# Setup and first attention without a meeting between them, and 64-key values as two full products

## The diff under test

The meeting between setup and first attention goes, and later meetings are numbered from 0. SyncE no longer waits for the parameters: it issues them behind the tokens and goes on to the first step; `ident` is now the first load of all. GpSimd's parameter work moves to step 2 (`prepare_later`), VectorE waits for the parameters ahead of its first residual addition, and the two bias products with their drains move to the end of the phase. TensorE's `VO` products move into step -3 behind its key products, in four PSUM banks, and VectorE drains them there. Some buffers move so that the setup's operands and the first tiles do not overlap: `wvT`, `wo0` and `w_k0` lie in `probsT`, `pkvT` and `probs`. VectorE splits `w_k0` after the tables instead of ahead of them.

In the attentions with 64 keys, ScalarE writes the transposed tokens that feed the values twice side by side (`yT`, or `cT` in the cross-attentions), and the value projection is one product of 128 stationary columns for each sequence instead of two of 64. Queries and keys read one of the two copies.

```diff
@@ -247,7 +247,7 @@
             return v
 
         loads = [(cols[:, :], a["cols"]), (rows[:, :, :], a["rows"].partition_broadcast(P)),
-                 (ident[:, :], a["ident"]), (token_mask[:, :], a["token_mask"]),
+                 (token_mask[:, :], a["token_mask"]),
                  (w_l0ff1[:, :], a["l0_W1"]), (w_l0ff2[:, :, :], a["l0_W2"]),
                  (w_l1ff1[:, :], a["l1_W1"]), (w_l1ff2[:, :, :], a["l1_W2"]),
                  (w_l2[:, :, :], a["l2_W"]), (w_router[:, :], a["router"]), (before_tok[:, :], a["before_tok"]),
@@ -300,16 +300,16 @@
 
 
 
-        wvT = carve((H, P), 0)[0:DK]
-        wo0 = carve((H, P))[0:DK]
-        wr = carve((H, DK))
+        wvT, wo0 = probsT[0:DK], pkvT[0:DK]
+        w_k0 = probs[:, 0:H * DK // KL].rearrange("p j k -> p (j k)")
+        wr = carve((H, DK), 2 * H * KL)
         peT = carve((KL,))
-        w_k0 = carve((H * DK,))
+        taken[0] = 2 * H * KL + H * P
         bias_gap = carve((H // 2,))
         gap_wide = carve((H // 2, P))
         content_bias = sb("content_bias", [P, H // 2])
         position_bias = sb("position_bias", [P, H // 2])
-        l0_loads = {"rel": [(wr, a["l0_Wr"]), (peT, a["peT"]), (content_bias[:, :], a["l0_cb"]),
+        l0_loads = {"rel": [(ident[:, :], a["ident"]), (wr, a["l0_Wr"]), (peT, a["peT"]), (content_bias[:, :], a["l0_cb"]),
                             (position_bias[:, :], a["l0_pb"])],
                     "qk": [(w_k0, a["l0_Wk"]), (w_q0[:, :], a["l0_Wq"])],
                     "vo": [(wvT, a["l0_WvT"]), (wo0, a["l0_Wo"])]}
@@ -359,8 +359,6 @@
                 load_tokens(t, t)
             for dst, src in loads:
                 e.dma_start(dst, src).then_inc(sem("params_loaded"), 16)
-            e.wait_ge(sem("params_loaded"), 16 * len(loads))
-            meet(e, 0)
 
             def step(k, u, has):
...
@@ -388,15 +386,17 @@
         def l0_pool(e, c):
             e.memset(half_power[:, :], -0.5)
             e.memset(zeros[:, :], 0.0)
-            e.wait_ge(sem("params_loaded"), 16 * len(loads))
-            e.tensor_copy(ident_16[:, :], ident[:, :])
-            e.tensor_copy(bv_wide[:, 0], col("sa_bv").to_broadcast([P, P]))
-            e.tensor_copy(bv_wide[:, 1], col("ca_bv").to_broadcast([P, P])).then_inc(sem("bases"), 1)
-            e.tensor_tensor(bases[:, 0], row("ln11_b"), row("ca1_bo"), ALU.add)
-            meet(e, 0)
-            e.memset(blank[:, :, 0:D], 0.0)
-            e.memset(blank[:, :, D + 1:ROW], 0.0)
-            e.tensor_copy(blank[:, :, D:D + 1].bitcast(U32), ids[:, 2 * NT:].unsqueeze(2)).then_inc(sem("blank_ready"), 1)
+            e.wait_ge(sem("l0_table_drained"), 6)
+
+            def prepare_later():
+                e.wait_ge(sem("params_loaded"), 16 * len(loads))
+                e.tensor_copy(ident_16[:, :], ident[:, :])
+                e.tensor_copy(bv_wide[:, 0], col("sa_bv").to_broadcast([P, P]))
+                e.tensor_copy(bv_wide[:, 1], col("ca_bv").to_broadcast([P, P])).then_inc(sem("bases"), 1)
+                e.tensor_tensor(bases[:, 0], row("ln11_b"), row("ca1_bo"), ALU.add)
+                e.memset(blank[:, :, 0:D], 0.0)
+                e.memset(blank[:, :, D + 1:ROW], 0.0)
+                e.tensor_copy(blank[:, :, D:D + 1].bitcast(U32), ids[:, 2 * NT:].unsqueeze(2)).then_inc(sem("blank_ready"), 1)
 
             def fetch_expert(k):
                 e.dma_start(e_raw[:, :], a["e_W"][bass.ds(k, 1)].rearrange("a p c -> p (a c)"))\
@@ -419,6 +419,8 @@
             def step(k, u, has):
                 n = 4 * k + u
                 piece = 2 * k + u // 2
+                if isinstance(n, int) and n == 2:
+                    prepare_later()
                 if has(0) and u % 2 == 0:
                     fetch_expert(piece)
...
@@ -451,7 +453,7 @@
                 used[0] += 1
                 wait(e, sem("l0_table_drained"), n - 1)
                 return PS[:, n % 2]
-            e.wait_ge(sem("l0_rel_loaded"), 64)
+            e.wait_ge(sem("l0_rel_loaded"), 80)
             for q in range(2):
                 o = bank()
                 for i in range(4):
@@ -468,18 +470,8 @@
                     ch = 4 * (g // 2) + i
                     ins = e.matmul(o[:, i * P:(i + 1) * P], gap_wide[r, ch], rT[r, ch], start=True, stop=True)
                 ins.then_inc(sem("l0_table_done"), 1)
-            e.wait_ge(sem("l0_vo_loaded"), 32)
-            for g in range(4):
-                o = bank()
-                for i in range(4):
-                    h = head_at(4 * g + i)
-                    ins = e.matmul(o[:, i * P:(i + 1) * P], wvT[:, h], wo0[:, h], start=True, stop=True)
-                ins.then_inc(sem("l0_table_done"), 1)
-            e.wait_ge(sem("bases"), 1)
-            for i, n in enumerate(("sa", "ca")):
-                ins = e.matmul(PS[:, 2, P * i:P * i + P], bv_wide[:, i], w_out[n][:, :], start=True, stop=True)
-            ins.then_inc(sem("bases"), 1)
-            meet(e, 0)
+            e.wait_ge(sem("l0_qk_loaded"), 32)
+            e.wait_ge(sem("l0_table_drained"), 6)
 
             def step(k, u, has):
                 n = 4 * k + u
@@ -562,6 +554,8 @@
                             for hh in range(2):
                                 g, r = 2 * half + hh, slice(DK * hh, DK * hh + DK)
                                 if i == 0:
+                                    if isinstance(n, int) and n == -2:
+                                        e.wait_ge(sem("l0_table_drained"), 6 + g + 1)
                                     if has(1):
                                         e.wait_ge(sem("l0_rows_done"), 4 * (n + 1) + g + 1)
...
@@ -586,34 +580,42 @@
                                                    (w_k0_hi[:, at:at + P], w_k0_lo[:, at:at + P]),
                                                    (x_hi0[:, :], x_lo0[:, :]))
                         ins.then_inc(sem("l0_k_done"), 1)
+                if isinstance(n, int) and n == -3:
+                    e.wait_ge(sem("l0_vo_loaded"), 32)
+                    for g in range(4):
+                        e.wait_ge(sem("l0_rel_kept"), g + 1)
+                        for i in range(4):
+                            h = head_at(4 * g + i)
+                            ins = e.matmul(PS[:, 4 + g, i * P:(i + 1) * P], wvT[:, h], wo0[:, h], start=True, stop=True)
+                        ins.then_inc(sem("l0_table_done"), 1)
             walk_ahead(e, NT, step)
+            e.wait_ge(sem("bases"), 1)
+            for i, n in enumerate(("sa", "ca")):
+                ins = e.matmul(PS[:, 2, P * i:P * i + P], bv_wide[:, i], w_out[n][:, :], start=True, stop=True)
+            ins.then_inc(sem("bases"), 1)
 
         def l0_vector(e, c):
             e.memset(rel_bias[:, :, 0:1], 0.0)
-            e.wait_ge(sem("l0_rel_loaded"), 64)
+            e.wait_ge(sem("l0_rel_loaded"), 80)
             e.tensor_tensor(bias_gap, position_bias[:, :], content_bias[:, :], ALU.subtract).then_inc(sem("l0_setup_kept"), 1)
             e.wait_ge(sem("l0_setup_kept"), 1)
             e.tensor_copy(gap_wide, bias_gap.unsqueeze(2).to_broadcast([P, H // 2, P])).then_inc(sem("l0_gap_wide"), 1)
-            e.wait_ge(sem("l0_qk_loaded"), 32)
-            e.tensor_copy(w_k0_hi[:, :], w_k0).then_inc(sem("l0_setup_kept"), 1)
             n = 0
             for q in range(2):
                 e.wait_ge(sem("l0_table_done"), n + 1)
                 e.tensor_copy(rT[:, 4 * q:4 * q + 4], PS[:, n % 2].rearrange("p (i k) -> p i k", i=4))\
                     .then_inc(sem("l0_table_drained"), 1)
                 n += 1
+            for g in range(4):
+                e.wait_ge(sem("l0_table_done"), n + 1)
+                e.tensor_copy(rel_bias[:, 4 * g:4 * g + 4, 1:KL + 1], PS[:, n % 2].rearrange("p (i k) -> p i k", i=4))\
+                    .then_inc(sem("l0_table_drained"), 1)
+                n += 1
+            e.wait_ge(sem("l0_qk_loaded"), 32)
+            e.tensor_copy(w_k0_hi[:, :], w_k0).then_inc(sem("l0_setup_kept"), 1)
             e.wait_ge(sem("l0_setup_kept"), 2)
-            e.tensor_tensor(w_k0_lo[:, :], w_k0, w_k0_hi[:, :].bitcast(F32), ALU.subtract)
-            for to in (rel_bias[:, :, 1:KL + 1], VO[:, :, :]):
-                for g in range(4):
-                    e.wait_ge(sem("l0_table_done"), n + 1)
-                    e.tensor_copy(to[:, 4 * g:4 * g + 4], PS[:, n % 2].rearrange("p (i k) -> p i k", i=4))\
-                        .then_inc(sem("l0_table_drained"), 1)
-                    n += 1
-            e.wait_ge(sem("bases"), 2)
-            for i, bias in enumerate(("sa_bo", "ca_bo")):
-                e.tensor_tensor(bases[:, 1 + i], PS[:, 2, P * i:P * i + P], row(bias), ALU.add)
-            meet(e, 0)
+            e.tensor_tensor(w_k0_lo[:, :], w_k0, w_k0_hi[:, :].bitcast(F32), ALU.subtract)\
+                .then_inc(sem("l0_setup_kept"), 1)
 
             def step(k, u, has):
...
@@ -667,6 +669,8 @@
                     normalise(0)
                     normalise(1)
                 if has(0):
```

(37 more changed lines are left out.)

## The computation

```python
def layer_norm(x, g, b, eps=1e-05): ...

def _L0_xattn_ref(layer_input, memory, ...):       # 64 sequences of 64 tokens, D=128, 16 heads of 64
    kv = jnp.concatenate([memory, layer_input], axis=1)               # 128 keys
    q = (layer_input @ Wq).reshape(b, q_len, n_head, d_head)
    k = (kv @ Wk).reshape(b, kl, n_head, d_head)
    v = (kv @ Wv).reshape(b, kl, n_head, d_head)
    r = (pe @ Wr).reshape(kl, n_head, d_head)
    ac = jnp.einsum('bqhd,bkhd->bhqk', q + content_bias, k)
    bd = rel_shift(jnp.einsum('bqhd,khd->bhqk', q + position_bias, r))
    scores = (ac + bd) * (1.0 / np.sqrt(d_head))
    scores = jnp.where(slf_attn_mask[:, None, :, :], jnp.float32(-1000000000.0), scores)
    attn = jax.nn.softmax(scores, axis=-1)
    ctx = jnp.einsum('bhqk,bkhd->bqhd', attn, v).reshape(b, q_len, n_head * d_head)
    out = layer_norm(layer_input + ctx @ Wo, ln1_g, ln1_b)
...
def _attention(v_in, k_in, q_in, mask, Wv, Wk, Wq, Wo, bo):           # 16 heads of 8, 64 keys
    v = jnp.einsum('nkhd,ed->nkhe', v, Wv)
    k = jnp.einsum('nkhd,ed->nkhe', k, Wk)
    q = jnp.einsum('nqhd,ed->nqhe', q, Wq)
    energy = jnp.einsum('nqhd,nkhd->nhqk', q, k)
    energy = jnp.where(mask == 0, jnp.float32(-1e+20), energy)
    attn = jax.nn.softmax(energy / jnp.sqrt(jnp.float32(E)), axis=-1)
    out = jnp.einsum('nhqk,nkhd->nqhd', attn, v).reshape(N, Sq, E)
    return out @ Wo.T + bo
...
x = _L0_xattn_ref(x, ctx_1024, ...)   # relative attention, feed-forward
x = _L1_xattn_ref(x, ctx_1024, ...)   # self-attention, cross-attention, feed-forward
x = _L2_xattn_ref(x, ctx_1024, ...)   # gated fusion with the pooled context
x = _L3_xattn_ref(x, ctx_1024, ...)   # self-attention, cross-attention, mixture of experts
```

## Where the time went without the edit

| | before |
|---|---|
| time, median of 3 runs | 2080.19 us (2080.02 to 2080.28) |
| profiled execution, its own time | 2078.7 us |
| span of the profile | 2077.1 us |
| TensorE matmul busy | 1656.3 us (80%) |
| TensorE weight load busy | 1290.7 us (62%) |
| VectorE busy | 1377.0 us (66%) |
| ScalarE busy | 1139.2 us (55%) |
| GpSimd busy | 960.6 us (46%) |
| mean granted TensorE clock | 0.905 of full |

### One profiled run, no edit

One profiled execution on the slowest core, in us unless ns is written; L12 is line 12 of the kernel. 1 busy time (PEld: TensorE's weight loads), 2 busy tenths in 40 slices (PEclk: granted clock), 3 DMA queues, 4 the chain that ended last, 5 costly groups with the idle time before them and its releaser, 6 DMA issues. The chain is left out here.

```text
span 2077.1 us, 56431 instructions
## 1 busy us (share of the span) xinstructions
PE 1656.3 (80%) x17626; PEld 1290.7 (62%) x17626; DVE 1377.0 (66%) x4296; ACT 1139.2 (55%) x3291; POOL 960.6 (46%) x1443
## 2 busy tenths in 40 slices
PE   5899999999996799998887844599988862219882
PEld 5788888888875666666665721366666651217771
DVE  2677777777775478877776459677777752127783
ACT  1677777777763255566664412377777740007771
POOL 1444444444433344556664424444444434435773
PEclk9999999999998899999998967699999975559996
DMA  6776666666650222210000000000000000016665
GB/s 184 146 161 146 150 145 150 150 152 147 139 127 11 75 88 98 89 52 16 15 15 6 0 1 0 3 0 0 3 11 11 11 5 29 27 51 209 212 221 155
DMA packets 214507, 166.84 MB, mean 80 GB/s; under 512 B 27344, under 2 KB 188496, under 8 KB 214160
## 3 DMA queue, kind: packets, MB, share of 16 engines
q1 hardware_dynamic: 205840, 142.85, 27.5%
q0 software_dynamic: 8576, 22.88, 3.2%
HBM read 91.92 MB, written 73.76 MB: 80 GB/s over the span
## 5 line engine op out<-in xcount | busy, mean ns | idle before, releaser
L842 POOL TENSOR_TENSOR sb_work<-sb_work,sb_cols 128x512 f32<-128x512 f32 x128 | 134.1, 1048 | 299.6 <-ACT sb_work L1056 190.9
L701 ACT ACTIVATE sb_probs<-sb_probs,sb_work 128x128 f32<-128x128 f32 x512 | 198.5, 405 | 112.7 <-DVE sb_work L626 112.7
L983 DVE TENSOR_REDUCE sb_work<-PS 128x8 f32<-128x512 f32 x256 | 175.4, 685 | 53.3 <-PE PS L883 53.3
L280 POOL TENSOR_SCALAR sb_next_var_eps<-sb_next_moments 128x1 f32<-128x1 f32 (+1 forms) x184 | 43.3, 235 | 322.4 <-DVE sb_next_moments L275 322.1
L1021 ACT ACTIVATE sb_work<-sb_work 128x512 f32<-128x512 f32 x256 | 161.2, 630 | 56.2 <-DVE sb_work L985 55.9
L861 PE MATMUL PS<-sb_ident,sb_work 128*128 128x128 f32 x1024 | 165.0, 285 | 33.4 <-ACT sb_work L1021 28.0
L985 DVE TENSOR_TENSOR sb_work<-PS,sb_work 128x512 f32<-128x512 f32 x256 | 177.1, 692 | 8.8
L861 PEld LDWEIGHTS PS<-sb_ident,sb_work 128*128 128x128 f32 x1024 | 114.4, 143 | 68.3 <-ACT sb_work L1021 55.0
L906 PE MATMUL PS<-sb_v_ones,sb_work 128*64 128x18 f32 x4096 | 144.6, 213 | 1.9 <-ACT sb_work L1027 1.8
L906 PEld LDWEIGHTS PS<-sb_v_ones,sb_work 128*64 128x64 f32 x4096 | 132.2, 139 | 19.6 <-issue 7.3
L1027 ACT ACTIVATE sb_work<-PS 128x512 f32<-128x512 f32 x256 | 139.4, 595 | 4.7 <-PE PS L861 1.5
(11 more groups left out here) (274 smaller groups left out, 4477.6 us busy)
## 6 DMA issues: line engine op xcount, KB each, us to landing
rel_scratch<-sb_work SPq DMA_DIRECT2D x64, 516.0 KB, 7.8
sb_work<-rel_scratch SPq DMA_DIRECT2D x64, 512.0 KB, 6.6
expert_rows<-sb_blank SPq DMA_DIRECT2D x36, 520.0 KB, 2.9
sb_w_up<-expert_halves SPq DMA_DIRECT2D x23, 512.0 KB
sb_w_down<-expert_halves SPq DMA_DIRECT2D x23, 512.0 KB
expert_halves<-sb_e_halves POOLq DMA_DIRECT2D x16, 512.0 KB, 5.9
sb_work<-expert_rows SPq DMA_DIRECT2D x23, 260.0 KB
sb_e_raw<-e_W POOLq DMA_DIRECT2D x16, 256.0 KB, 6.7
```

The lines of the kernel that those rows point to most:

```text
L701: ins = e.activation(probs[:, j], probs[:, j], ACT.Exp, bias=neg_max[:, j:j + 1], scale=-1.0, accum_out=row_sum[:, j:j + 1])
L842: e.tensor_tensor(k_masked[:, u], k_sb[:, u].rearrange("p (b k) -> p b k", b=2).unsqueeze(2) .to_broadcast([P, 2, 4, S]), col("place").uns ...
L983: e.tensor_reduce(top, mine, AX.X, ALU.max).then_inc(sem("att_max_ready"), 1)
```

## Timing with the edit

Run time went down by 1.5%.

The changed kernel takes 2050.52 us (median, 2046.56 to 2051.81) against 2080.24 us of the kernel before in the same comparison: ratio 0.9848, 95% interval 0.9827 to 0.9869, so 29.7 us (1.5%) faster. The forecast was 2049 us between 2036 and 2063. The profiled execution took 2051.81 us and its span is 2050.2 us.

What follows compares the result with a forecast made beforehand. The prediction took the start as bound by loads and the 128 steps of the 64-key attentions as a chain carried by TensorE: 2080.2 - 16 - 15 = 2049 us, between 2036 and 2063.

Steps and rivals of the forecast that it cites:

- The start is bound by loads; the store moves by 17 us: Start: SyncE must issue every parameter before the first scratch store, which leaves at about 32 us instead of 48.98; 17 us gone.
- the 17 to 19 forecast: Start: transposes begin after tables and token loads, near 20 us, so the engines are some 17 to 19 us earlier.
- The sixteen products that make the value-output weights hide: First attention: these products (7.16 us of TensorE) move behind the first key products and hide under the store's trip to memory.
- About 1 us for the two bias products at the phase's end: End of the start's phase: the two bias products moved there take back about 1 us of the 17 us gained.
- Two full products save 0.15 to 0.2 us, and 0.12 us a step remain: 64-key attentions: full products need two thirds to three quarters of 0.59 us; 0.12 us a step counted, 15 us in all.
- The doubled copy is nearly free: 64-key attentions: ScalarE's doubled copy adds at most 0.28 us, estimated 0.1, in time in which TensorE has other work.

## Afterwards

### Why the prediction was right

The time fell in the range and 1.5 us from the forecast, because the change has two causes of nearly equal size that add up: the first tile's work now runs while the parameters are still being loaded (with the start alone changed the kernel was 13.1 us faster, 2064.45 against 2077.53 us), and the 64-key value projection is shorter on TensorE's chain (with the values alone changed it was 15.4 us faster, 2062.13 us). Together they measured 29.7 us. The second size was right by luck in part: two terms that the forecast did not have nearly cancel.

- *The start is bound by loads; the store moves by 17 us.* Right. The forecast took the first store of relative scores to leave when SyncE has issued the last parameter, about 32 us. It left at 32.62 in place of 48.98, although VectorE had its data ready at 27.26 (48.89 before). So the engines were 21.6 us earlier, more than the 17 to 19 forecast, and it made no difference, since SyncE came last. Two more runs show both halves of this. With SyncE waiting again for all parameters the store left at 36.00, so 13 of the 16.4 us are the meeting's and only 3.4 the wait's. With the 2 MB residual X loaded in runs of 16 KB in place of 512-byte pieces SyncE did not stall behind it and the store left at 27.80.
- *What the forecast left unsaid there:* it argued as if the store's landing followed at the same distance. In the changed kernel it did (8.7 us from store to read, 8.6 before). Where the store left earlier still it did not: with the last eight loads issued behind it, 11.5 us passed, and with X in long runs 10.2. In the first of these, leaving 4.5 us earlier brought the landing only 1.7 us forward. The Trainium skill's page "DMA: Bandwidth & Descriptors", section "Queues, rings and completion order", says that each DMA engine takes the descriptors of one issuer's ring in their order; by that rule the transfers of a store start only behind those of loads issued before it. The traces agree in part: with loads in flight ahead of it the store took from 28.14 to 39.59 and from 27.80 to 38.02, with none from 48.98 to 57.57; but in the changed kernel, where the last loads were issued right ahead of it, it took no longer than with none (8.7 against 8.6 us). How many bytes ahead it takes to be felt was not measured.
- *The sixteen products that make the value-output weights hide.* Right: they took 3.83 us, from 28.91 to 32.74, when the store could not leave yet, and VectorE still waited 6.88 us for the store's landing afterwards. Ahead of the meeting they had taken 7.16 us; TensorE did not idle in them there, but one pass took 417 ns in place of 272, and no run shows why.
- *About 1 us for the two bias products at the phase's end.* Too dear: from the first attention's last product with the value-output weights to the first product of the feed-forward it is 20.9 us, and was 21.1. The start's part was 16 us in the forecast and is 14.5 at the end of the first attention (13.1 in device time by itself). Single profiles spread as much as this differs: with the changed start that last product starts at 615.2 us, at 615.6 (start alone) and at 613.0 (the value products left as halves on the doubled tokens); with the old start at 629.7 and at 628.9 (values alone). The first exponential comes 16.3 us earlier (49.7 against 66.0). The second tile's store then took 12.3 us from its issue to the read behind it, against 11.1 before, but that doesn't explain the rest: with the start alone changed it took 10.7, and the phase ended no earlier. Where 1 to 2 us of the start's gain go was not settled.
- *Two full products save 0.15 to 0.2 us, and 0.12 us a step remain.* The size of the remainder held: the two pairs of attentions lost 14.4 us of 728.4, 0.11 us for each of 128 steps, against the 15 us forecast. The way there was another. What was saved on TensorE itself was more: from the key product's start to the output product's 0.90 us became 0.67. Of these 0.23 us, 0.14 are the products (0.59 to 0.45, just under the 0.15 to 0.2 forecast) and 0.09 the distance from the key product to them, 0.31 us before the 64-column weights and 0.22 before the full ones, which the forecast did not have. Nor did it have the wait of the next item, about 0.11 us a step; that the two nearly cancel is luck. The Trainium skill's page "TensorEngine Tiling (Array Packing)", section "Key Properties", says that a change of tiling mode drains TensorE, and the longer distance before the half-width products fits that; no run here tests it apart from the width.
- *Where the rest of the 0.23 us went.* Over 128 steps it is 29 us, twice the 14.4 realized. TensorE's idle time ahead of the probability transposes rose by 13.6 us, from 33.4 to 47.0. ScalarE's exponentials end most of that idle time, 28.0 us of it before and 35.2 after, so about half of the rise. Here are the two groups, first from the page of the changed kernel, then the same group from the groups of lines of the kernel before (busy, mean ns | idle before, releasers):

```profile
L871 PE MATMUL PS<-sb_ident,sb_work 128*128 128x128 f32 x1024 | 166.2, 286 | 47.0 <-ACT sb_work L1029 35.2
```

```profile
L861 PE MATMUL PS<-sb_ident,sb_work 128*128 128x128 f32 x1024 | 165.0, 285 | 33.4 <-ACT sb_work L1021 28.0 <-issue 3.7 <-DVE sb_work L993 1.5
```

  TensorE arrives earlier at these transposes, and what they wait for, the exponentials above all, which hang on VectorE's subtraction, does not come as much earlier. The rise comes with the full products alone (47.2 us of idle time with only the values changed, 33.4 with only the start changed). About half of the saving was turned into waiting.
- *The doubled copy is nearly free.* Right: estimated at 0.1 us more, it takes 0.38 in place of 0.28. With the copy doubled and the products left as halves, the two pairs took 730.5 us against 729.2 with the narrow copy. In the step looked at, ScalarE had waited 0.5 us for VectorE right behind the copy, and that wait shrank to 0.4; that fits how little of it was felt.

### What to carry to other kernels

A meeting that waits for all parameters holds every engine for the one load that comes last. Find the first consumer of each load, wait there, and then look at the queue that issues them: here the issuing engine's program order became the next bound, and where the store left earlier still, its landing did not keep up. When a burst on the busiest engine gets shorter, expect to keep only what the engine that feeds its next step allows; here that was 14.4 of about 29 us, and the 13.6 us more of idle time ahead of the next group of instructions account for nearly all of the rest.

### What the runs showed of the hardware

- SyncE stalled 8.74 us at the issue of a 192 KB load when the load before it had 512-byte pieces (X, 2 MB), and 0.48 us when the same bytes came in pieces of 16 KB; the DMA rate between 20 and 28 us rose from 330 to 415 GB/s. The two rows are from the windows of the changed kernel and of the run with long rows (stretch, us, busy of PE, PEld, DVE, ACT and POOL, granted clock, DMA share, GB/s):

```profile
20.00:28.00 8.00, 7.86 (x66) 7.32 (x67) 2.74 (x5) 3.29 (x10) 4.12 (x3) 0.79 1.04 330
```

```profile
20.00:28.00 8.00, 7.87 (x62) 7.39 (x63) 2.99 (x6) 2.93 (x10) 4.04 (x3) 0.73 1.06 415
```

- Two f32 products with 128 stationary columns took 0.45 us where four with 64 had taken 0.59 for the same output, and they started 0.22 us behind the key product's start in place of 0.31.
- A store of 2 x 516 KB took 8.6 us from issue to landing with nothing under way, 8.7 with the last loads issued right ahead of it, 10.2 with loads ahead that landed 5 us after its issue, and 11.5 with a 2 MB load of 512-byte pieces in flight ahead of it and eight loads behind.
